# Attention output, routing and experts on one core: the routing and expert stages share one block, and ScalarE's pad rows are issued ahead of its last two weight copies

**Trace summary.** The page is one execution under the profiler, slowest core; times in us unless marked ns, Lnnn a source line. Parts: engine busy times, 40 slices in busy tenths (PEclk is TensorE's granted clock), DMA queues, the critical chain, the costliest instruction groups (busy, mean ns, idle before and its releaser), DMA issues. The chain is left out here.

```text
span 1754.1 us, 29582 instructions
## 1 busy us (share of the span) xinstructions
PE 1631.0 (93%) x9040; PEld 804.0 (46%) x9040; DVE 1172.6 (67%) x3195; ACT 947.3 (54%) x2069; POOL 553.5 (32%) x842
## 2 busy tenths in 40 slices
PE   7799998899999999999999999998885799999996
PEld 3367655333333333333333333332774355555554
DVE  6632788799888888888888888860765243434342
ACT  6043554166667667676777767767654233333332
POOL 3441338073505003030030300000376244444443
PEclk9899998699999999999999999999986899999999
DMA  5000000321030300303003030000457577777775
GB/s 162 1 7 19 1 2 7 61 42 22 2 61 2 62 2 1 62 2 61 2 2 62 2 61 2 2 1 7 138 193 271 116 130 130 129 130 129 131 125 72
DMA packets 252194, 105.76 MB, mean 60 GB/s; under 512 B 208064, under 2 KB 247880, under 8 KB 252040
## 3 DMA queue, kind: packets, MB, share of 16 engines
q1 hardware_dynamic: 233296, 80.62, 21.6%
q0 software_dynamic: 13392, 18.49, 6.2%
q10 hardware_dynamic: 5352, 4.76, 0.8%
HBM read 30.88 MB, written 23.67 MB: 31 GB/s over the span
## 5 line engine op out<-in xcount | busy, mean ns | idle before, releaser
L1675 ACT ACTIVATE prob<-pS 128x512 f32<-128x512 f32 (+3 forms) x1280 | 597.1, 534 | 256.3 <-PE pS L1563 133.9
L1732 DVE TENSOR_REDUCE mx<-pM 128x1 f32<-128x512 f32 x768 | 503.0, 685 | 70.3 <-PE pM L1543 66.5
L1543 PE MATMUL pM<-KT,QT 96*128 96x512 bf16 (+3 forms) x1280 | 443.6, 356 | 8.7 <-DMA QT<-Qt 4.7
L1559 PE MATMUL pS<-QT,KT 99*128 99x512 bf16 (+3 forms) x1280 | 416.2, 350 | 3.7 <-ACT prob L1675 2.9
L1578 PE MATMUL pO<-prob,VV 128*32 128x512 f32 (+3 forms) x2560 | 299.9, 540 | 14.6 <-ACT prob L1675 14.3
L1728 DVE CUSTOM_DVE_ANT_0 junk<-pM,mask_row 128x128 bf16<-128x128 f32 (+3 forms) x512 | 241.5, 484 | 46.2 <-PE pM L1543 42.9
L2413 PE MATMUL pH<-w13T,QKV 128*128 x568 | 256.8, 595 | 15.4 <-ACT QKV L2439 15.4
L1543 PEld LDWEIGHTS pM<-KT,QT 96*128 96x128 bf16 x1280 | 124.0, 98 | 268.5 <-DVE mx L1732 110.0
L1468 POOL CAST mpart<-mneg 128x16 bf16<-128x16 f32 x32 | 6.8, 211 | 663.2 <-DVE mneg L1740 663.2
L2472 DVE TENSOR_TENSOR QKV<-QKV,pH 128x512 f32<-128x512 f32 x71 | 48.8, 688 | 233.7 <-issue 199.8
L1559 PEld LDWEIGHTS pS<-QT,KT 99*128 99x128 bf16 x1280 | 123.4, 98 | 143.2 <-ACT prob L1675 79.6
(11 more groups left out here) (356 smaller groups left out, 1954.2 us busy)
## 6 DMA issues: line engine op xcount, KB each, us to landing
raw<-in_ffn_w_dram SPq DMA_DIRECT2D x48, 256.0 KB
QKV<-queue SPq DMA_DIRECT2D x71, 136.0 KB, 2.6
out_dram<-x ACTq DMA_DIRECT2D x8, 512.0 KB
x<-_attn_hidden_states_dram SPq DMA_DIRECT2D x14, 256.0 KB, 5.4
QKV<-QKV SPq DMA_TRANSPOSE x142, 2.5
QT<-mrow SPq DMA_DIRECT2D x128, 3.0 KB
out_dram<-QKV POOLq DMA_INDIRECT x71, 3.9
wc_s<-in_attn_Wc_dram SPq DMA_DIRECT2D x1, 1024.0 KB, 8.2
```

The source lines that it names most:

```text
L1543: last = nc.tensor.matmul(pM[:, bank, 0:w], QT[0:ROWS, par, h, qt * P:(qt + 1) * P], KT[0:ROWS, par, 512 * part:512 * part + w], start=Tru ...
L1559: last = nc.tensor.matmul(pS[:, p % NSC, lo:512], KT[0:ROWS + 3, par, kt * P:(kt + 1) * P], QT[0:ROWS + 3, par, h, 512 * c + lo:512 * c + ...
L1675: nc.scalar.activation(prob[:, n % 3, h, lo:512], pS[:, p % NSC, lo:512], ACT.Exp, scale=SCALE).then_inc(s.head_exp, 1)
L1732: nc.vector.reduce_max(mx[:, h, qt, part:part + 1], pM[:, plan.bank[item], 0:w], AX.X).then_inc(s.unit_max, 1)
```

**Starting point.**

| What | Value |
|---|---|
| time, median of 3 runs | 1745.84 us (1744.45 to 1746.79) |
| profiled execution | 1756.45 us, span 1754.1 us |
| granted TensorE clock, mean | 0.965 of full speed |
| TensorE busy | 1631.0 us, 93% of the span |
| chain that ended last, by engine | PE 21%, DMA 1%, all else 0% |
| the same by line | pH L2413 14%, pY L2424 7% |
| pH matmuls, L2413 | x568, 256.8 us busy, 15.4 us idle before them, behind ACT L2439 |
| pY matmuls, L2424 | x568, 134.4 us busy, 2.2 us idle before them |
| load of a tile (`QKV<-queue`), issue to landing | median 2.6 us |
| tables: last one (`tile_in`, L2295) | starts at 1353.70 us, takes 0.20 us |

**Reference program.**

```
x = x + attn @ wo.T
h = rmsnorm(x, ln2_w)                       # (4096, 256)
rprobs = softmax(h @ gate_w.T)              # 8 experts
topw, topi = top_k(rprobs, 2); topw = topw / sum(topw)
for e in range(8):                          # FFN = 512
    g = silu(h @ w1[e].T) * (h @ w3[e].T)
    out = out + (g @ w2[e].T) * wfull[:, e:e+1]
x = x + out
```

**Patch.** Both stages now run in one block: on each engine the expert program stands behind the routing program. The PSUM tiles of both stages are views of one allocation of eight banks. SyncE waits for the tables, the spare block, all scatters and all pad rows before its first tile load; GpSimd waits for the stores of x; TensorE waits for the tables and for the last weight copy; ScalarE waits for the tables. ScalarE's four pad writes are issued in the last beat ahead of its last two weight copies. Nothing that the instructions compute is changed.

```diff
@@ stages_layer2
             stage7(nc, sb, ps, sem, locals(), v)
-            stage8(nc, sb, ps, sem, locals(), v)
...
+TABLE = 17 + E - 1
...
-        pA = ps("pA7", [P, 2, C, P], F32, ctx)
-        pH = ps("pH7", [P, 2, C, P], F32, ctx)
-        pX = ps("pX7", [P, G, H], F32, ctx)
-        pL = ps("pL7", [P, 8, 2 * G, E], F32, ctx)
-        pW = ps("pW8", [P, RP, 512], F32, ctx)
+        bank = ps("bank7", [P, 8, 512], F32, ctx)
+        pW = bank[:, 0:RP, :]
+        pX = bank[:, 3:5, :].rearrange("p b (k h) -> p (b k) h", h=H)
+        pA = bank[:, 5, :].rearrange("p (j c n) -> p j c n", j=2, c=C)
+        pH = bank[:, 6, :].rearrange("p (j c n) -> p j c n", j=2, c=C)
+        pL = bank[:, 7, :].rearrange("p (a g e) -> p a g e", a=8, e=E)
...
@@ SyncE, end of routing
-                sp.wait_ge(s.acc_in, 16 * NQ)
+            sp.wait_ge(s.tab_chain, TABLE)
             sp.wait_ge(s.trash_in, 16)
+            sp.wait_ge(s.scattered, 32 * T)
             sp.wait_ge(s.padded, 16 * E)
@@ GpSimd, end of routing
-                pool.wait_ge(s.scattered, 32 * T)
+            pool.wait_ge(s.acc_in, 16 * NQ)
@@ ScalarE, in the loop over beats
                 weights_out(ws[2 * quarter:3 * quarter])
+                if beat == LATE - 1:
+                    act.wait_ge(s.pads_known, 2)
+                    for e in range(1, E, 2):
+                        row = act.value_load(v.pad_at[0:1, e:e + 1], min_val=0, max_val=E * CAP)
+                        act.dma_start(v.queue[bass.ds(row, P), :], padr[:, e, :]).then_inc(s.padded, 16)
                 weights_out(ws[3 * quarter:])
...
-                act.wait_ge(s.pads_known, 2)
-                for e in range(1, E, 2):
-                    row = act.value_load(v.pad_at[0:1, e:e + 1], min_val=0, max_val=E * CAP)
-                    act.dma_start(v.queue[bass.ds(row, P), :], padr[:, e, :]).then_inc(s.padded, 16)
@@ end of stage7
+        with nc.Block() as block:
+            @block.sync
+            def _(sp):
+                route_sync(sp)
+                experts.expert_sync(sp)
...
@@ stage8
-        pH = ps("pH8", [P, 2, 2, FFN], F32, c2)
-        pY = ps("pY8", [P, 2, 512], F32, c2)
+    pH = v.bank[:, 0:4, :].rearrange("p (j a) n -> p j a n", a=2)
+    pY = v.bank[:, 4:6, :]
...
@@ TensorE, ahead of the tiles
+        pe.wait_ge(route.tab_chain, TABLE)
+        pe.wait_ge(route.wT_out, NW)
@@ ScalarE, ahead of the tiles
+        act.wait_ge(route.tab_chain, TABLE)
```

More of the change, by code:

```diff
@@ L1859, in bank_of, with route_sync, raw_load @@
             return (n if n < CUT else n + 1) % RP
+        def route_sync(sp):
+            def raw_load(n):
+                if n >= R:
+                    sp.wait_ge(s.wT_mm, n - R + 1)
+                if n < N1:
+                    sp.dma_start(raw[:, n % R, :].rearrange("p (a h) -> p a h", a=2),
+                                 w13v[:, n, :, :]).then_inc(raw_in[n % R], 16)
+                else:
+                    sp.dma_start(raw[:, n % R, :], w2v[:, n - N1, :]).then_inc(raw_in[n % R], 16)
+            sp.dma_start(ln2c[:, :], u.ln2_w.rearrange("(c p) -> p c", p=P), allow_slow_non_contiguous=True).then_inc(s.ln_in, 16)
+            for beat in range(LATE):
+                if beat == 2:
+                    sp.wait_ge(s.pad_in, 1)
+                    sp.dma_start(v.queue[E * CAP:E * CAP + P, :], pad).then_inc(s.trash_in, 16)
+                for n in weights_in(beat):
+                    raw_load(n)
+            sp.wait_ge(s.pads_known, 2)
+            for e in range(0, E, 2):
+                row = sp.value_load(v.pad_at[0:1, e:e + 1], min_val=0, max_val=E * CAP)
+                sp.dma_start(v.queue[bass.ds(row, P), :], padr[:, e, :]).then_inc(s.padded, 16)
+            sp.wait_ge(s.tab_chain, TABLE)
+            sp.wait_ge(s.trash_in, 16)
+            sp.wait_ge(s.scattered, 32 * T)
+            sp.wait_ge(s.padded, 16 * E)
@@ new lines, in route_pool, with root2, scatter @@
+        def route_pool(pool):
+            def root2(q):
+                four = slice(G * q, G * q + G)
+                pool.wait_ge(s.square, G * q + G)
+                nc.gpsimd.tensor_scalar(rstd[:, 3, four], rstd[:, 2, four], 1.0 / H, 1e-5, ALU.mult,
+                                        ALU.add).then_inc(s.eps2, 1)
+                pool.wait_ge(s.eps2, q + 1)
+                nc.gpsimd.tensor_tensor(rstd[:, 4, four], rstd[:, 3, four], u.halfpow[:, :].to_broadcast([P, G]),
+                                        ALU.pow).then_inc(s.rstd2, 1)
+            def scatter(q, first, count):
+                if first == 0:
+                    pool.wait_ge(s.h, G * q + G)
+                    pool.wait_ge(s.share, q + 1)
+                    pool.wait_ge(s.slots, q + 1)
+                for n in range(first, first + count):
+                    t, a = G * q + n // 2, n % 2
+                    nc.gpsimd.indirect_dma_start(
+                        out=v.queue[:, :], out_offset=bass.IndirectOffsetOnAxis(ap=slots[:, t, a:a + 1], axis=0),
+                        in_=QKV[:, t, 0:REC], in_offset=None).then_inc(s.scattered, 16)
+            nc.gpsimd.iota(iota_i[:, :], pattern=[[1, E]], base=0, channel_multiplier=0).then_inc(s.consts, 1)
+            nc.gpsimd.memset(tri[:, :], 1.0).then_inc(s.consts, 1)
+            nc.gpsimd.iota(v.jrow_i[:, :], pattern=[[1, NTAB]], base=0, channel_multiplier=0).then_inc(s.consts, 1)
+            pool.wait_ge(s.consts, 3)
+            nc.gpsimd.tensor_copy(v.jrow[:, :], v.jrow_i[:, :]).then_inc(s.consts2, 1)
+            nc.gpsimd.tensor_copy(iota8[:, :], iota_i[:, :]).then_inc(s.consts2, 1)
+            nc.gpsimd.affine_select(out=tri[:, :], in_=tri[:, :], compare_op=ALU.is_gt, fill=0.0, base=0,
+                                    pattern=[[1, P]], channel_multiplier=-1).then_inc(s.tri_in, 1)
+            nc.gpsimd.iota(column_i, pattern=[[1, P]], base=0, channel_multiplier=0).then_inc(s.pad_consts, 1)
+            nc.gpsimd.iota(self_i[:, :], pattern=[[0, 1]], base=0, channel_multiplier=1).then_inc(s.pad_consts, 1)
+            pool.wait_ge(s.pad_consts, 2)
+            nc.gpsimd.tensor_copy(column, column_i).then_inc(s.pad_consts, 1)
+            nc.gpsimd.tensor_copy(self_f[:, :], self_i[:, :]).then_inc(s.pad_consts, 1)
+            nc.gpsimd.memset(pad, 0.0).then_inc(s.ids_in, 1)
+            pool.wait_ge(s.ids_in, 1)
+            nc.gpsimd.iota(pad[:, ID:ID + 1].bitcast(I32), pattern=[[0, 1]], base=0,
+                           channel_multiplier=1).then_inc(s.pad_in, 1)
+            nc.gpsimd.iota(QKV[:, :, ID:ID + 1].bitcast(I32).rearrange("p t a -> p (t a)"), pattern=[[P, T]], base=0,
+                           channel_multiplier=1).then_inc(s.ids_in, 1)
+            pool.wait_ge(s.ids_in, 2)
+            for beat in range(1, LATE):
+                if beat >= 3:
+                    scatter(beat - 3, 0, 4)
+                if beat <= NQ:
+                    root2(beat - 1)
+                if beat >= 3:
+                    scatter(beat - 3, 4, 4)
+            pool.wait_ge(s.acc_in, 16 * NQ)
@@ new lines, in route_pe, with turn_attended, project, turn_h @@
+        def route_pe(pe):
+            def turn_attended(i):
+                if i >= 1:
+                    pe.wait_ge(s.aT_out, i)
+                for j in range(2):
+                    for c in range(C):
+                        last = nc.tensor.transpose(pA[:, j, c, :], QKV[:, 2 * i + j, c * P:(c + 1) * P], ident[:, :])
+                last.then_inc(s.aT_mm, 1)
+            def project(i):
+                pe.wait_ge(s.aT_out, i + 1)
+                if i >= 2:
+                    pe.wait_ge(s.x2, 2 * i - 2)
+                for j in range(2):
+                    for c in range(C):
+                        last = nc.tensor.matmul(pX[:, 2 * (i % 2) + j, :], aT[:, i % 2, j, c, :], v.woT[:, c, :],
+                                                start=(c == 0), stop=(c == C - 1))
+                    last.then_inc(s.proj, 1)
+            def turn_h(i):
+                pe.wait_ge(s.x2, 2 * i + 2)
+                if i >= 1:
+                    pe.wait_ge(s.hT_out, i)
+                for j in range(2):
+                    for c in range(C):
+                        last = nc.tensor.transpose(pH[:, j, c, :], QKV[:, 2 * i + j, c * P:(c + 1) * P],
+                                                   ident[:, :])
+                last.then_inc(s.hT_mm, 1)
+            def logits(i):
+                if i == 0:
+                    pe.wait_ge(s.gw_ready, C)
+                pe.wait_ge(s.hT_out, i + 1)
+                q = i // 2
+                if i % 2 == 0 and q >= 1:
+                    pe.wait_ge(s.soft, 2 * (q - 1) + 1)
+                if i % 2 == 0 and q >= 2:
+                    pe.wait_ge(s.place, q - 1)
+                for j in range(2):
+                    for c in range(C):
+                        last = nc.tensor.matmul(logits_at[:, 2 * (i % 2) + j, :], hT[:, i % 2, j, c, :], gws[:, c, :],
```

(333 more changed lines are left out.)

573 lines of the change are left out of this document (138 added, 435 removed).

**Forecast.** TensorE, nearly always busy from the first expert product, was taken to bound the kernel. Pads 2.6 us plus meeting 0.9 us gave 3.5 us, perhaps half a microsecond more; 3.8 us was used: 1742.0 us, range 1738.8 to 1745.2 us.

**After the run.** The edit hardly moved the run time (-0.28%).

| | before | changed |
|---|---|---|
| time, median | 1746.62 us (8 runs, 1744.45 to 1749.29) | 1741.57 us (8 runs, 1739.61 to 1745.37) |
| ratio | | 0.9972, 95% interval 0.9962 to 0.9981 |
| profiled execution | 1756.45 us, span 1754.1 us | 1741.61 us, span 1739.7 us |
| granted TensorE clock | 0.965 | 0.966 |
| TensorE busy | 1631.0 us | 1630.1 us |

The kernel is 5.05 us faster by the medians (1746.62 - 1741.57). The two spans lie 14.4 us apart, so the traces show more than the change. Most of the surplus is that the routing stage ran late in that one execution of before, whose time is 10 us over the median.

A forecast was written before the change was run, and what follows sets the result against it.

The forecast's parts named there:

- TensorE sets the end: Expert stage: TensorE nearly always busy from 1371.45 us to 1754.1 us; an earlier first product brings the end forward about equally.
- moving the pad writes takes off 2.6 us: End of routing: ScalarE issues its pads from about 1355.2 us instead of 1357.84 us, 2.6 us earlier.
- the scatters, all issued by 1355.58 us, would not take over as the last wait by much: End of routing: with pads earlier, neither the last scatter nor SyncE's pad issues (end 1357.64 us) becomes the last wait by much.
- the meeting gives back 0.9 us: Between the stages: of 1.3 us for meeting, next block's start and row number reading, some 0.9 us goes.
- a warm start of the expert code: Start of the expert stage: engines need not start its code cold, perhaps half a microsecond more gain.
- the 1362.7 us reckoned with: Before the first tile load: last pad block, issued about 0.9 us before 1361.36 us, lands at about 1362.7 us.
- a pause for instructions: Routing: the longer straight program moves 3 to 7 us idle stretches; one more on the path makes about 1750 us; slower 0.07.

**Why the time was forecast nearly right and its cause was not.**

The main cause of the result is a DRAIN of GpSimd, 5.287 us long. It stood at the end of the routing block, which each engine closes with such an instruction. It counts as no busy time, and every engine waited for it. Merging the routing and the expert block drops it. With GpSimd's DRAIN left out of the kernel before and both blocks kept, the kernel took 1741.93 us against 1747.56 us (ratio 0.9965, 0.9953 to 0.9976). The change itself took 1741.57 us against 1746.62 us (0.9972, 0.9962 to 0.9981).

- **That TensorE sets the end, and that what brings the first expert product forward brings the end forward: held.** From the first tile load to the first product it was 7.44 us before and after, and from there to the end 382.5 to 384.4 us in eight traces, whatever the seam was. That spread goes with the granted TensorE clock in the first 7 us of expert products, 0.80 of full speed in the shortest and 0.56 to 0.58 in the three longest.
- **That moving the pad writes takes off 2.6 us, as the last thing that the first load waited for: wrong.** This was the largest term of the sum, and nothing of it can be measured. With the pad writes moved alone the kernel took 1747.00 us against 1747.64 us (ratio 1.000, 0.9988 to 1.0012), and with them put back in the merged kernel 1741.79 us (0.9971).
- **The step that failed is that the scatters, all issued by 1355.58 us, would not take over as the last wait by much.** GpSimd's side was the last wait already, in the very trace that the sum was read from. An issue isn't a landing, and after the landing GpSimd still had work that the page doesn't count as busy. The last scatter of that trace was issued at 1354.62 us, GpSimd branched out of its program at 1357.6 us, and its DRAIN ran from 1357.76 to 1363.05 us. SyncE had the pad rows by 1362.8 us and was through its part of the block's end at 1363.02 us, before the DRAIN was. In all three traces with that DRAIN the first load is issued 0.97 us after its end, so even in this one an earlier pad write would have given nothing.
- **The profiled execution wasn't typical.** Its time was 10 us over the median, and idle stretches in routing (2.94 us ahead of ScalarE's weight copy at 1354.28 us) had left ScalarE's last weight copies and pads behind the scatters. In a second trace of the same kernel the pads were issued by 1345.57 us, the last scatter at 1345.44 us, and the pads were down 0.8 us before GpSimd was released.
- **That the meeting gives back 0.9 us, and a warm start of the expert code some 0.3 us: the right place with the wrong content and size.** A plain meeting of the five engines inside the merged kernel cost nothing that can be measured (1740.84 us, 0.9970). Branches, the start of the second block and the block's own meeting together cost 0.28 us at the seam: 3.57 us from the last scatter's issue to the first load with two blocks and no DRAIN, against 3.29 us merged. No run measured a cold start of the code by itself. The 5.3 us were in the DRAIN. A DRAIN put into the merged kernel, together with the meeting, brought the seam back to 8.47 us and the time to 1744.78 us (0.9990, 0.9978 to 1.0001). That is 3.5 us of loss by the ratios, uncertain by some 3 us, for 5.18 us at the seam.
- **The total: 3.8 us forecast, 5.05 us measured, 1742.0 us against 1741.57 us.** It came near by luck: a term of 2.6 us that was worth nothing stood in for a term of 5.3 us that was taken for 1.2 us. The sum as written slips too: 3.5 us and half a microsecond are 4.0 us, and 3.8 us was used. And the last pad write started 0.34 us before 1361.36 us, not 0.9 us, though its landing at 1362.8 us is near the 1362.7 us reckoned with.
- **That a pause for instructions might land on the path: not seen.** Idle stretches that end in nothing the profile names stand in routing (in the trace of before 4.39 us ahead of ScalarE's copy at 1342.89 us and 3.67 us ahead of TensorE's products at 1343.62 us). No run shows what they are, and none ties them to the change. The last scatter was issued between 1343.1 and 1354.6 us in eight traces of both kinds of kernel.

**What to carry to other kernels.**

Where two blocks meet, read every engine's last instructions by the line that opens the block, those not counted as busy too, before a sum is made of the waits: here a row that no group of the page shows held nearly all of the gain, 5.3 of 5.6 us at the seam. If GpSimd already waits for its own DMAs to land and no other work of it is in flight, try the block's end without its DRAIN before rewriting two stages as one. Where the profiled execution lies well over the median, check the order at the seam in a second trace: two chains that end 0.3 us apart in one may be 6 us apart in the next.

**What the runs showed of the hardware that was not expected.**

GpSimd's DRAIN behind 64 landed scatters took 5.287 us in all three traces of the two-block kernels that have it, and 5.289 us where it was put in by hand, with all the scatters landed beforehand each time. At the other block ends of the kernel before the same instruction took 1.156, 2.647, 0.654 and 0.298 us, and 3.403 us at the very end, while SyncE's took 0.007 us at the same seam. What its length goes by was not tried.

The Trainium skill, in "VectorE: DVE Perf Modes", section "The DRAIN you can't avoid", tells of DRAINs of a constant 12 ns or so on all five engines, which come from a program's preamble and postamble. The DRAINs of this case stand at the ends of blocks inside the program and aren't constant: at the seam in the trace of before SyncE's took 7 ns, ScalarE's 157 ns and GpSimd's 5,287 ns. The Trainium skill's "DMA: Bandwidth & Descriptors", section "Two DMAs through the same engine are not ordered", says that once the full increment has arrived on a DMA's semaphore, its data has landed. That is why the scatters' own wait suffices for the loads that follow; the kernels without the DRAIN rest on that wait. No run here tests the rule.
